# K/V projection of a fused transformer block: one float32 matmul against three fp32r passes over split halves

## The chip, the cores and the metric

The kernel runs on the 8 cores of one Trainium2 chip. Each core takes one half (128 tokens) of one of four sequences, with no exchange between cores. The metric is device time in microseconds of the slowest core; the median of the runs is what is compared. Engines: PE (TensorE; PEld is its weight load), DVE (VectorE), ACT (ScalarE), POOL (GpSimd), SP (SyncE, here only the queue that issues loads).

## The reference

```python
x = x + 0.5 * ffn(layernorm(x))          # effective weight W + B@A, per-column norm and magnitude
x = x + attn(layernorm(x))
x = x + 0.5 * ffn(layernorm(x))

def attn(h):                              # 256 tokens, HID 512, 32 query heads, 8 K/V heads, D 128
    q, k, v = h @ Wq, h @ Wk, h @ Wv      # Wk and Wv: 512 x 1024, in 8 groups of 128 columns
    g = k
    qs, ks = softmax(q), softmax(k)       # over the head dimension
    gs = log_sigmoid(g) / 16
    o_lin = gla_scan(qs, ks, v, gs)       # gated linear attention
    y = sliding_window_attn(rope(q), rope(k), v)   # window 64
    return bf16(0.5 * y + 0.5 * o_lin) @ Wo
```

## The kernel before

A core holds two tiles of 128 tokens, `OWN` and `PAST` (its own half and the one ahead of it). After a first FFN and two layernorms, the turned activations lie in `xT` (128 x 4 k-tiles x 2 x 128). The attention then runs over 8 units (`UNITS`), one for each K/V head with its four query heads. For each unit three weight blocks are loaded: `wkv_raw` (Wk and Wv of the head side by side, 128 x 4 x 256, 512 KB), `wq_raw` and `wo_raw` (1 MB each), each in two buffers.

`project_kv` (L323 to L334, the matmul itself is L331) makes K and V of a unit: for each of the two token tiles, four matmuls with an `xT` block as the stationary operand and 256 columns of `wkv_raw` as the moving one, accumulated in `kv_bank`. The profile shows each float32 matmul as two MATMUL records with two weight loads. In all that is 8 units x 2 tiles x 4 = 64 matmuls, 128 records. ACT copies the bank to `kv` (`copy_kv`, L515), from where K goes to the rope, the softmax and the gates.

The work is software-pipelined by hand. The order of each engine's program is the order of the code, and all waits are semaphores:

- PE in iteration `u`: turn rope(K) (L366, L367), `project_kv(u + 1, OWN)`, turn rope(q) (L375), `project_kv(u + 1, PAST)`, window scores (L387), turn the softmaxes (L394, L400), half of `project_q(u + 1)` (L317), one matmul of the output projection (L350), the linear scores (L417, which wait for `qg` and `kg` of DVE), and then the rest: L422, L317, L342, L429, L350, the turn of `mix` (L437), L350, L446, L450. The output projection in iteration `u` is that of unit `u - 1`; its last matmul raises `out_made`.
- ACT in iteration `u`: `krT`, `o_bf`, `qrT` (L576), the two exponentials of the gates `dec` (L582, L583, which raise `gates_made`), `copy_kv(u + 1)`, the exponentials of the scores (L589), `exp_k`, `k2`, `krawT`, `state`, `mT`, `soften`, `exp_q`.
- DVE in iteration `u`: the masked scores (L795), then `qg` (L803, waits for `gates_made`) and `kg` (L811, L812), then `vmix`, `prepare_k(u + 1)`, `linm`, `mix` and the preparation of unit `u + 1`.
- POOL in iteration `u`: `widen_o(u - 1)`, `rope_k`, `rope_q`, `scale_k`, `scale_q` of unit `u + 1`.
- SP issues in iteration `g`: `load_wkv(g + 2)`, `load_wq(g + 2)`, `load_wo(g + 1)`. The last waits for `out_made` of unit `g - 1`, and everything behind it in the queue waits with it:

```python
            def load_wkv(g):
                if g >= 2:
                    sp.wait_ge(kv_made, g - 1)
                sp.dma_start(wkv_raw[g % 2][:, :, :], wkv[g]).then_inc(wkv_in[g % 2], 16)
            def load_wo(g):
                if g >= 2:
                    sp.wait_ge(out_made, g - 1)
```

The loads of units 2 and 3 stand ahead of the first wait for `out_made` in this queue. After that, the block `wkv_raw` of unit `g`, for `g` from 4 to 7, is issued behind `wo_raw` of unit `g - 2` near the end of iteration `g - 3`, with `wq_raw` right behind it, and `project_kv(g)` reads it in iteration `g - 1`.

Two other places matter. Before the loop, `copy_norm(1, t)` on ACT (L484) copies the turned second layernorm to `xT`, and `project_q(0)` and `project_kv(0)` follow it. Elsewhere in the kernel one matmul already takes fp32r operands: the low-rank product of the FFN weight (L291, `lora_r`, 128 x 512).

Of the kernel before, what the change touches and what calls it, by code (L numbers as in the profile page):

```python
# [11 lines left out]
P = 128  # L12
# [56 lines left out]
def layer_program(nc, xs, wq, wkv, wo, fwT, lora, mag, consts, out):  # L69
    ctx = ExitStack()  # L70
    with ctx:
# [23 lines left out]
        xn = [sb(f"xn{i}", [P, HID]) for i in range(HALVES)]  # L95
        xT = sb("xT", [P, KT, HALVES, P])
        stat = sb("stat", [P, HALVES, 6])
        meanvar = sb("meanvar", [P, HALVES, 2])
        rstd = sb("rstd", [P, HALVES])

        wq_raw = [sb(f"wq_raw{i}", [P, KT, QW]) for i in range(QBUF)]
        wkv_raw = [sb(f"wkv_raw{i}", [P, KT, 2 * D]) for i in range(2)]
        wo_raw = [sb(f"wo_raw{i}", [P, GRP, HID]) for i in range(2)]
        lora_split_sb = sb("lora_split_sb", [P, 2, HID], F32R)
# [57 lines left out]
        x_in, wq_in, wkv_in, wo_in = sems("x_in"), sems("wq_in", QBUF), sems("wkv_in"), sems("wo_in")  # L162
        linm_cleared = sem("linm_cleared")
        ident_in, tables_in, lora_in, mag_in, fw_in = (
# [37 lines left out]
        def _(sp):  # L202
# [5 lines left out]
            def load_wkv(g):  # L208
                if g >= 2:

                    sp.wait_ge(kv_made, g - 1)
                sp.dma_start(wkv_raw[g % 2][:, :, :], wkv[g]).then_inc(wkv_in[g % 2], 16)
# [31 lines left out]
        def _(pe):  # L244
# [9 lines left out]
            def ffn(r, t):  # L254

                pe.wait_ge(xT_made[r], tile_count(r, t))
                for k in range(KT):
                    if r == 0 and t == OWN:
                        pe.wait_ge(eff_made, k + 1)
                    mm = pe.matmul(ffn_bank[t][:, :], xT[:, k, t, :], effT[:, k, :], start=k == 0, stop=k == KT - 1)  # L260
                mm.then_inc(ffn_made, 1)

            def sum_squares():
# [42 lines left out]
            def project_q(u, parts):  # L306
# [8 lines left out]
                for k in parts:  # L315
                    first, last = k == 0, k == KT - 1
                    mm = pe.matmul(q_bank[:, :], xT[:, k, OWN, :], wq_raw[u % QBUF][:, k, :], start=first, stop=last)  # L317
                if last:
                    mm.then_inc(q_made, 1)

            def project_kv(u, tiles=(OWN, PAST)):
                if u == 0:
                    pe.wait_ge(ffn_scaled, 2)  # L323
                else:
                    pe.wait_ge(kv_copied, u)
                pe.wait_ge(wkv_in[u % 2], 16 * (u // 2 + 1))
                for t in tiles:
                    if u == 0:
                        pe.wait_ge(xT_made[1], tile_count(1, t))
                    for k in range(KT):  # L330
                        mm = pe.matmul(kv_made_in[:, t, :, :], xT[:, k, t, :], wkv_raw[u % 2][:, k, :],  # L331
                                       start=k == 0, stop=k == KT - 1)
                if tiles[-1] == PAST:
                    mm.then_inc(kv_made, 1)  # L334
# [145 lines left out]
        def _(act):  # L480
            def copy_norm(r, t):
                act.wait_ge(xn_turned[r], tile_count(r, t))
                turned = norm_bank[t][:, :].rearrange("p (k t) -> p k t", k=KT)
                act.activation(xT[:, :, t, :], turned, ACT.Copy).then_inc(xT_made[r], 1)  # L484

            def copy_norm_halves():

                for half in range(2):
                    act.wait_ge(xn_turned[2], half + 1)
                    act.activation(xT[:, half * KT // 2:(half + 1) * KT // 2, OWN, :],  # L490
                                   norm_bank[half][:, 0:HID // 2].rearrange("p (k t) -> p k t", k=KT // 2), ACT.Copy)\
                       .then_inc(xT_made[2], 1)

            act.dma_start(lora_sb[0:STACK, :, :], lora).then_inc(lora_in, 16)
# [8 lines left out]
            act.wait_ge(scale_spread, 1)  # L503
            act.activation(colscale[:, :], spread_bank[:, :], ACT.Copy).then_inc(scale_made, 1)
            copy_norm(1, OWN)
            copy_norm(1, PAST)

# [59 lines left out]
            for u in range(UNITS):  # L567
# [11 lines left out]
                if last:  # L579
                    copy_o(u - 1)  # L580
                act.wait_ge(dec_made, u + 1)
                act.activation(dec[u % 2][:, 0:KEYS], dec[u % 2][:, 0:KEYS], ACT.Exp, scale=-1.0 / GATE_NORM)  # L582
# [36 lines left out]
        def _(dve):  # L619
# [37 lines left out]
            def add_square(k):  # L657
# [4 lines left out]
                dve.tensor_tensor(effsq[0], effsq[0], effsq[k], ALU.add).then_inc(squares_added, 1)  # L662

            dve.memset(lora_sb[STACK:P, :, :], 0.0).then_inc(lora_padded, 1)
            statistics(0, OWN)
# [26 lines left out]
            add_ffn(1, PAST)  # L692
            statistics(1, PAST)
            normalise(1, PAST)

# [79 lines left out]

            dve.memset(linm[:, 0:2, W:P], 0.0).then_inc(linm_cleared, 1)
            max_q(0)
            rotate_q(0)
# [84 lines left out]
        def _(pool):  # L863
# [24 lines left out]
            def scale_k(u):  # L888
# [97 lines left out]
```

## Time and profile before

| what | value |
|---|---|
| median of 3 runs | 174.52 us (174.2 to 174.95) |
| the profiled execution | 174.21 us |
| its span on the slowest core (core 1) | 172.3 us |
| spans of the 8 cores | 170.1 to 172.3 us |
| PE busy | 162.2 us (94%) |
| DVE busy | 104.8 us (61%) |
| ACT busy | 78.0 us (45%) |
| POOL busy | 41.2 us (24%) |
| DMA | 23.95 MB, 139 GB/s on average |

The span runs from a core's first instruction to its last; the profiled time is 1.9 us more, since it also holds what lies around the span. Busy shares are averages over the whole span. The chain of waits follows back from the last instruction to whatever released each step, so an engine that fills the chain is one that the end waits for. A time of landing is from the issue of a load to its semaphore.

### The profile page before, as it was taken

Reading aid. Unit: us, or ns where it says so; the run is one execution under the profiler, and the core shown is the slowest. Engines: PE = TensorE matmul, PEld = TensorE weight load, DVE = VectorE, ACT = ScalarE, POOL = GpSimd, SP = SyncE. Lnnn points to the kernel's source line nnn. Section 1 sums busy time; section 2 is a strip of 40 time slices with the busy share of each in tenths; the row PEclk is TensorE's granted clock in tenths of the full one; section 3 lists DMA queues with packets and bytes.
Section 4 is the critical chain, followed back from the end, with each engine's and each line's share of the span. In section 5 each row is a group of like instructions: output and inputs, shape, how many; then the busy total and the mean of one; then the engine's idle time right before and its main releaser. Section 6 shows DMA issues by size and latency. Waiting matters only on the chain.

```text
span 172.3 us, 2566 instructions; the slowest of 8 cores (170.1 to 172.3 us)
## 1 busy us (share of the span) xinstructions
PE 162.2 (94%) x762; PEld 115.3 (67%) x762; DVE 104.8 (61%) x341; ACT 78.0 (45%) x277; POOL 41.2 (24%) x53
## 2 busy tenths in 40 slices
PE   7559799989999999999999999999999999899993
PEld 7544536768588558766865796588558766668672
DVE  2399166448896867477577729862865577760222
ACT  2005201175685646546563746274646546634010
POOL 1030211152145116114401441052116014301010
PEclk9969879999999999999999999999999999999999
DMA  4989970029970005910880197029406000500001
GB/s 97 253 255 311 372 278 2 6 67 287 376 246 4 0 0 184 350 76 0 272 333 10 30 280 302 0 91 350 169 0 243 6 0 17 228 4 0 0 0 61
DMA packets 5165, 23.95 MB, mean 139 GB/s; under 512 B 704, under 2 KB 1088, under 8 KB 3104
## 3 DMA queue, kind: packets, MB, share of 16 engines
q1 hardware_dynamic: 4752, 23.07, 39.0%
q10 hardware_dynamic: 400, 0.72, 1.5%
q8 instruction: 6, 0.10, 0.2%
q14 instruction: 7, 0.06, 0.1%
HBM read 23.53 MB, written 0.26 MB: 138 GB/s over the span
## 4 chain that ended last, share of the span: by engine, by line
PE 78%; issue 10%; DMA 4%; DVE 4%; POOL 3%; ACT 1%; POOLq 0%; DVEq 0%
PE bank L317 16%; PE bank L331 16%; PE bank L350 10%; PE bank L260 5%; DMA x<-xs_dram 4%; PE bank L417 4%; PE bank L387 4%; PE bank L446 3%; PE bank L450 3%; PE bank L394 2%; PE bank L375 2%; PE bank L437 2%; PE bank L291 1%; PE bank L342 1%; PE bank L472 1%
## 5 line engine op out<-in xcount | busy, mean ns | idle before, releaser
L350 PE MATMUL bank<-wo_raw,o_wide 128*128 128x512 f32 x64 | 31.0, 594 | 0.0
L317 PE MATMUL bank<-wq_raw,xT 128*128 128x512 f32 x64 | 30.2, 594 | 0.0
L331 PE MATMUL bank<-wkv_raw,xT 128*128 128x256 f32 x128 | 30.1, 379 | 0.0
L331 PEld LDWEIGHTS bank<-wkv_raw,xT 128*128 128x128 f32 x128 | 23.2, 190 | 3.0 <-issue 0.5
L795 DVE CUSTOM_DVE_ANT_0 sc<-bank,cst 128x128 f32<-128x128 f32 x32 | 7.5, 288 | 19.9 <-PE bank L387 19.9
L875 POOL TENSOR_TENSOR rc_q<-rc_q,rs_q 128x512 f32<-128x512 f32 x8 | 10.3, 1292 | 35.8 <-DVE rs_q L715 35.8
L589 ACT ACTIVATE sc<-sc,scmin 128x128 f32<-128x128 f32 x32 | 12.4, 389 | 9.6 <-DVE scmin L795 9.6
L350 PEld LDWEIGHTS bank<-wo_raw,o_wide 128*128 128x128 f32 x64 | 11.0, 191 | 8.4 <-issue 8.1
L317 PEld LDWEIGHTS bank<-wq_raw,xT 128*128 128x128 f32 x64 | 10.9, 190 | 7.9 <-issue 7.6
L880 POOL TENSOR_TENSOR rc_k<-rc_k,rs_k 128x256 f32<-128x256 f32 x8 | 5.8, 726 | 38.9 <-DVE rs_k L729 38.9
L281 PEld LDWEIGHTS bank<-ones 128*128 128x128 f32 x72 | 11.6, 241 | 2.5 <-issue 1.4
L281 PE MATMUL bank<-ones 128*128 128x128 f32 x72 | 12.0, 327 | 1.0 <-POOL ones L864 1.0
L885 POOL TENSOR_TENSOR es_q<-es_q,erec_q 128x512 f32<-128x512 f32 x8 | 9.9, 1241 | 10.3 <-DVE erec_q L737 10.3
L484 ACT ACTIVATE xT<-bank 128x512 f32<-128x512 f32 x4 | 2.4, 597 | 20.5 <-PE bank L251 20.5
L525 ACT ACTIVATE es_q<-bank,nmax_q 128x128 f32<-128x128 f32 x32 | 11.2, 362 | 0.6 <-DVE rs_q L715 0.6
L417 PEld LDWEIGHTS bank<-kg,qg 128*128 128x128 f32 x64 | 8.2, 191 | 3.5 <-issue 2.9
L836 DVE SCALAR_TENSOR_TENSOR mix<-sc,srec,linm 128x128 f32<-128x128 f32 x32 | 9.2, 347 | 1.7 <-DVE linm L825 1.6
L609 ACT ACTIVATE mT<-bank 128x512 f32<-128x512 f32 x8 | 4.8, 598 | 10.0 <-PE bank L437 9.9
L387 PE MATMUL bank<-krT,qrT 128*128 128x128 f32 x64 | 8.5, 276 | 0.7 <-ACT qrT L576 0.7
L387 PEld LDWEIGHTS bank<-krT,qrT 128*128 128x128 f32 x64 | 8.3, 191 | 1.3 <-ACT qrT L576 0.9
L260 PE MATMUL bank<-effT,xT 128*128 128x512 f32 x16 | 8.9, 707 | 0.0
L870 POOL TENSOR_TENSOR rstd<-meanvar,minus_half 128x1 f32<-128x1 f32 x5 | 3.1, 616 | 23.5 <-DVE meanvar L634 23.5
(114 smaller groups left out, 297.1 us busy)
## 6 DMA issues: line engine op xcount, KB each, us to landing
wq_raw<-wq_dram SPq DMA_DIRECT2D x8, 1024.0 KB, 10.5
wo_raw<-wo_dram SPq DMA_DIRECT2D x8, 1024.0 KB, 7.1
wkv_raw<-wkv_dram SPq DMA_DIRECT2D x8, 512.0 KB, 8.6
effT<-fwT_dram SPq DMA_DIRECT2D x4, 256.0 KB, 8.3
cst<-consts_dram SPq DMA_DIRECT2D x1, 512.0 KB, 13.8
lora_sb<-lora_dram ACTq DMA_DIRECT2D x1, 384.0 KB, 6.7
x<-xs_dram SPq DMA_DIRECT2D x1, 256.0 KB, 6.5
x<-xs_dram ACTq DMA_DIRECT2D x1, 256.0 KB, 8.4
```

The costliest lines, as they stand in the source:

```text
L260: mm = pe.matmul(ffn_bank[t][:, :], xT[:, k, t, :], effT[:, k, :], start=k == 0, stop=k == KT - 1)
L281: pe.matmul(idle[:, 0:P], ones[:, :], ones[:, :], start=True, stop=True)
L317: mm = pe.matmul(q_bank[:, :], xT[:, k, OWN, :], wq_raw[u % QBUF][:, k, :], start=first, stop=last)
L331: mm = pe.matmul(kv_made_in[:, t, :, :], xT[:, k, t, :], wkv_raw[u % 2][:, k, :], start=k == 0, stop=k == KT - 1)
L350: mm = pe.matmul(out_bank[:, :], o_wide[u % 2][:, h, :], wo_raw[u % 2][:, h, :], start=False, stop=u == UNITS - 1 and h == GRP - 1, skip_g ...
L387: mm = pe.matmul(score_bank[:, r * P:(r + 1) * P], qrT[:, n, 2 * hp:2 * hp + 2, :].rearrange("p h t -> p (h t)"), krT[:, WIN_KEYS[n], :], ...
L417: mm = pe.matmul(lin_bank[:, r * P:r * P + LIN_COLS[n]], qg[:, n, 2 * hp:2 * hp + 2, :].rearrange("p h t -> p (h t)"), kg[:, LIN_KEYS[n]], ...
L525: a = act.activation(es_q[u % 2][:, h, :], q_bank[:, h * D:(h + 1) * D], ACT.Exp, bias=nmax_q[u % 2][:, h:h + 1], accum_out=esum_q[u % 2][ ...
L589: a = act.activation(sc[:, r, :], sc[:, r, :], ACT.Exp, scale=-1.0, bias=scmin[:, r:r + 1], accum_out=ssum[:, r:r + 1])
L836: m = dve.scalar_tensor_tensor(out=mix[:, r, :], in0=sc[:, r, :], scalar=srec[:, r:r + 1], in1=linm[:, r, :], op0=ALU.mult, op1=ALU.add)
L875: pool.tensor_tensor(rc_q[i][:, :, :], rc_q[i][:, :, :], rs_q[i][:, :, :], ALU.add).then_inc(q_roped, 1)
L885: pool.tensor_tensor(es_q[i][:, :, :], es_q[i][:, :, :], erec_q[i][:, :].unsqueeze(2).to_broadcast([P, GRP, D]), ALU.mult).then_inc(q_scal ...
```

## The change

The K/V projection alone is done in three fp32r passes. The weights and the activations are each split into a high half (the value rounded to fp32r) and a low half (the rest), and the product is high x high + high x low + low x high. The other matmuls stay float32.

- Weights, once for each unit: ACT makes `wkv_hi` (one Copy of 128 x 1024), POOL makes `wkv_lo` (one subtraction of 128 x 1024). `split_wkv(0)` and `split_wkv(1)` stand ahead of the loop; in iteration `u` from 0 to 5 both engines run `split_wkv(u + 2)`.
- Activations, once: ACT writes `xT_own` (for Q) and `xT_hi`; DVE writes `xT_lo` (`rest_norm`, one subtraction of 128 x 512 for each token tile).
- The load of `wkv_raw` waits for `wkv_lo_made` in place of `kv_made`; its place in SP's queue is the same.

```diff
@@ SP
             def load_wkv(g):
                 if g >= 2:
-                    sp.wait_ge(kv_made, g - 1)
+                    sp.wait_ge(wkv_lo_made, g - 1)
                 sp.dma_start(wkv_raw[g % 2][:, :, :], wkv[g]).then_inc(wkv_in[g % 2], 16)
@@ PE
+            def three(dst, a_hi, a_lo, b_hi, b_lo, start, stop):
+                pe.matmul(dst, a_hi, b_hi, start=start, stop=False)
+                pe.matmul(dst, a_hi, b_lo, start=False, stop=False)
+                return pe.matmul(dst, a_lo, b_hi, start=False, stop=stop)
...
-                pe.wait_ge(wkv_in[u % 2], 16 * (u // 2 + 1))
+                pe.wait_ge(wkv_hi_made, u + 1)
+                pe.wait_ge(wkv_lo_made, u + 1)
                 for t in tiles:
                     if u == 0:
-                        pe.wait_ge(xT_made[1], tile_count(1, t))
+                        pe.wait_ge(xT_hi_made, tile_count(1, t))
+                        pe.wait_ge(xT_lo_made, tile_count(1, t))
                     for k in range(KT):
-                        mm = pe.matmul(kv_made_in[:, t, :, :], xT[:, k, t, :], wkv_raw[u % 2][:, k, :],
-                                       start=k == 0, stop=k == KT - 1)
+                        mm = three(kv_made_in[:, t, :, :], xT_hi[:, k, t, :], xT_lo[:, k, t, :],
+                                   wkv_hi[u % 2][:, k, :], wkv_lo[u % 2][:, k, :], k == 0, k == KT - 1)
@@ ACT
             def copy_norm(r, t):
...
+                if t == OWN:
+                    act.activation(xT_own[:, :, :], turned, ACT.Copy).then_inc(xT_made[r], 1)
+                act.activation(xT_hi[:, :, t, :], turned, ACT.Copy).then_inc(xT_hi_made, 1)
...
+            def split_wkv(g):
+                act.wait_ge(wkv_in[g % 2], 16 * (g // 2 + 1))
+                if g >= 2:
+                    act.wait_ge(kv_made, g - 1)
+                act.activation(wkv_hi[g % 2][:, :, :], wkv_raw[g % 2][:, :, :], ACT.Copy).then_inc(wkv_hi_made, 1)
...
+            split_wkv(0)
             copy_norm(1, OWN)
+            split_wkv(1)
             copy_norm(1, PAST)
...
                 if last:
                     copy_o(u - 1)
+                if u + 2 < UNITS:
+                    split_wkv(u + 2)
                 act.wait_ge(dec_made, u + 1)
@@ DVE
+            def rest_norm(t):
+                dve.wait_ge(xT_hi_made, tile_count(1, t))
+                dve.tensor_tensor(xT_lo[:, :, t, :], norm_bank[t][:, :].rearrange("p (k t) -> p k t", k=KT),
+                                  xT_hi[:, :, t, :].bitcast(F32), ALU.subtract).then_inc(xT_lo_made, 1)
@@ POOL
+            def split_wkv(g):
+                pool.wait_ge(wkv_hi_made, g + 1)
+                pool.tensor_tensor(wkv_lo[g % 2][:, :, :], wkv_raw[g % 2][:, :, :], wkv_hi[g % 2][:, :, :].bitcast(F32),
+                                   ALU.subtract).then_inc(wkv_lo_made, 1)
...
             for u in range(UNITS):
                 if u >= 1:
                     widen_o(u - 1)
+                if u + 2 < UNITS:
+                    split_wkv(u + 2)
                 if u + 1 < UNITS:
                     rope_k(u + 1)
```

On ACT, in the first iteration of the loop, the program before reads as follows (L576 is `qrT`, L582 and L583 the gates, L515 `copy_kv`).

```order
L572 ACTIVATE krT<-bank 128x192
L576 ACTIVATE qrT<-bank 128x4x2x64
L582 ACTIVATE dec<-dec 128x320
L583 ACTIVATE dec<-dec 128x128
L515 ACTIVATE kv<-bank 128x512
```

The same place in the changed kernel, with what each row waits for (L517 is the new split):

```order
L599 ACTIVATE krT<-bank 128x192 [waits kr_turned]
L603 ACTIVATE qrT<-bank 128x4x2x64 [waits qr_turned]
L517 ACTIVATE wkv_hi<-wkv_raw 128x1024 [waits kv_made,wkv_in0]
L611 ACTIVATE dec<-dec 128x320 [waits dec_made]
L612 ACTIVATE dec<-dec 128x128
L542 ACTIVATE kv<-bank 128x512 [waits kv_made]
```

The split stands between `qrT` and the gates, and it waits for the load of the weights two units ahead. The same rows stand in iterations 1 to 5.

SP's program in the changed kernel, from the load of unit 2's K/V weights on (L218 is `load_wkv`, L224 `load_wq`, L229 `load_wo`):

```order
L218 DMA wkv_raw<-wkv_dram 128x1024 [waits wkv_lo_made]
L224 DMA wq_raw<-wq_dram 128x2048 [waits q_made]
L229 DMA wo_raw<-wo_dram 128x2048
L218 DMA wkv_raw<-wkv_dram 128x1024 [waits wkv_lo_made]
L224 DMA wq_raw<-wq_dram 128x2048 [waits q_made]
L229 DMA wo_raw<-wo_dram 128x2048 [waits out_made]
L218 DMA wkv_raw<-wkv_dram 128x1024 [waits wkv_lo_made]
```

Nothing moved in this queue; the last row shown is the load of unit 4, still behind a `wo_raw` load that waits for `out_made`.

## Rows read from the trace of the kernel before

**Rows 1.** Page, busy time of PE (us, share, instructions); span and clock of core 4.
```profile
PE 162.2 (94%) x762; PEld 115.3 (67%) x762; DVE 104.8 (61%) x341; ACT 78.0 (45%) x277; POOL 41.2 (24%) x53
...
core 4: 171.2 us, clock 0.989
```

**Rows 2.** Chain of waits, core 1, iteration 2: start us, us, engine, line, records.
```profile
65.96 0.11 PE bank L366
...
66.18 1.73 PE bank L331 x8
...
70.07 0.89 PE bank L387 x8
...
74.20 0.89 PE bank L417 x8
...
79.08 0.44 PE bank L437 x4
```

**Rows 3.** The same chain, core 1, before the loop.
```profile
12.51 0.85 PE bank L291 x2
13.36 3.56 PE bank L260 x8
...
20.58 4.96 PE bank L260 x8
```

**Rows 4.** Windows of 1 us, core 1: busy shares by engine, PE clock, DMA share, GB/s.
```profile
12.00:13.00 1.00, 1.00 (x5) 0.64 (x3) 1.00 (x2) 0.45 (x1) 0.55 (x1) 0.50 1.01 344
...
22.00:23.00 1.00, 1.00 (x3) 0.41 (x2) 0.93 (x3) 0.00 (x0) 0.00 (x0) 0.50 0.99 369
```

**Rows 5.** Timeline, core 1, iteration 2: start us, us, engine, line, operation.
```profile
64.64 0.43 SPq L212 DMA_DIRECT2D wkv_raw<-wkv_dram  x1
...
68.38 0.60 ACT L576 ACTIVATE qrT<-bank 128x512 f32<-128x512 f32 x1 [1.35 <-PE bank L375]
...
69.23 0.30 ACT L583 ACTIVATE dec<-dec 128x128 f32<-128x128 f32 x1
...
71.96 0.69 DVE L803 TENSOR_TENSOR qg<-bank,dec 128x512 f32<-128x512 f32 x1
...
72.83 0.28 DVE L812 TENSOR_TENSOR kg<-bank,dec 128x128 f32<-128x128 f32 x1
```

**Rows 6.** DMA, unit 4's `wkv_raw`, us to landing: cores 0, 1, 4, 5 in this order.
```profile
wkv_raw<-wkv_dram SPq DMA_DIRECT2D x1, 512.0 KB, 5.7
...
wkv_raw<-wkv_dram SPq DMA_DIRECT2D x1, 512.0 KB, 8.4
...
wkv_raw<-wkv_dram SPq DMA_DIRECT2D x1, 512.0 KB, 9.2
...
wkv_raw<-wkv_dram SPq DMA_DIRECT2D x1, 512.0 KB, 6.4
```

**Rows 7.** Timeline, issue of that load on cores 0, 4, 5 in this order.
```profile
62.47 0.43 SPq L212 DMA_DIRECT2D wkv_raw<-wkv_dram  x1
...
63.53 0.43 SPq L212 DMA_DIRECT2D wkv_raw<-wkv_dram  x1
...
63.02 0.43 SPq L212 DMA_DIRECT2D wkv_raw<-wkv_dram  x1
```

**Rows 8.** Page, groups of instructions: busy us, mean ns | idle before, releaser.
```profile
L875 POOL TENSOR_TENSOR rc_q<-rc_q,rs_q 128x512 f32<-128x512 f32 x8 | 10.3, 1292 | 35.8 <-DVE rs_q L715 35.8
...
L484 ACT ACTIVATE xT<-bank 128x512 f32<-128x512 f32 x4 | 2.4, 597 | 20.5 <-PE bank L251 20.5
```

**Rows 9.** Timeline and chain, core 1, iteration 0: the end of `kg`, the start of L417.
```profile
43.39 0.28 DVE L812 TENSOR_TENSOR kg<-bank,dec 128x128 f32<-128x128 f32 x1
...
43.89 0.99 PE bank L417 x8
```

**Rows 10.** Timeline, core 1: DVE L754 in iteration 1, and before iteration 2 beside POOL.
```profile
49.66 0.41 DVE L754 SCALAR_TENSOR_TENSOR lnk<-krawT,lnk 128x256 f32<-128x256 f32 x1
...
64.79 0.58 DVE L754 SCALAR_TENSOR_TENSOR lnk<-krawT,lnk 128x256 f32<-128x256 f32 x1 [0.99 <-ACT lnk L551]
```

More of the change, by code:

```diff
@@ L96, in layer_program @@
         xT = sb("xT", [P, KT, HALVES, P])
+        xT_own = sb("xT_own", [P, KT, P])
+        xT_hi = sb("xT_hi", [P, KT, HALVES, P], F32R)
+        xT_lo = sb("xT_lo", [P, KT, HALVES, P], F32R)
         stat = sb("stat", [P, HALVES, 6])
@@ L102, in layer_program @@
         wkv_raw = [sb(f"wkv_raw{i}", [P, KT, 2 * D]) for i in range(2)]
+        wkv_hi = [sb(f"wkv_hi{i}", [P, KT, 2 * D], F32R) for i in range(2)]
+        wkv_lo = [sb(f"wkv_lo{i}", [P, KT, 2 * D], F32R) for i in range(2)]
         wo_raw = [sb(f"wo_raw{i}", [P, GRP, HID]) for i in range(2)]
@@ L162, in layer_program @@
         x_in, wq_in, wkv_in, wo_in = sems("x_in"), sems("wq_in", QBUF), sems("wkv_in"), sems("wo_in")
-        linm_cleared = sem("linm_cleared")
+        wkv_hi_made, wkv_lo_made = sem("wkv_hi_made"), sem("wkv_lo_made")
+        xT_hi_made, xT_lo_made, linm_cleared = sem("xT_hi_made"), sem("xT_lo_made"), sem("linm_cleared")
         ident_in, tables_in, lora_in, mag_in, fw_in = (
@@ L316, in project_q @@
                     first, last = k == 0, k == KT - 1
-                    mm = pe.matmul(q_bank[:, :], xT[:, k, OWN, :], wq_raw[u % QBUF][:, k, :], start=first, stop=last)
+                    mm = pe.matmul(q_bank[:, :], xT_own[:, k, :], wq_raw[u % QBUF][:, k, :], start=first, stop=last)
                 if last:
@@ L483, in copy_norm @@
                 turned = norm_bank[t][:, :].rearrange("p (k t) -> p k t", k=KT)
-                act.activation(xT[:, :, t, :], turned, ACT.Copy).then_inc(xT_made[r], 1)
+                if r == 0:
+                    act.activation(xT[:, :, t, :], turned, ACT.Copy).then_inc(xT_made[r], 1)
+                    return
+                if t == OWN:
+                    act.activation(xT_own[:, :, :], turned, ACT.Copy).then_inc(xT_made[r], 1)
+                act.activation(xT_hi[:, :, t, :], turned, ACT.Copy).then_inc(xT_hi_made, 1)
             def copy_norm_halves():
@@ L693, in _ @@
             statistics(1, PAST)
+            rest_norm(OWN)
             normalise(1, PAST)
@@ L776, in _ @@
             dve.memset(linm[:, 0:2, W:P], 0.0).then_inc(linm_cleared, 1)
+            rest_norm(PAST)
             max_q(0)
@@ L907, in _ @@
             invert_root(1, OWN)
+            split_wkv(0)
             invert_root(1, PAST)
+            split_wkv(1)
             rope_q(0)
```

## The prediction, made before the changed kernel ran

> **What bounds the kernel now.** I read the busy times first: PE works 94% of the span, no other engine more than 61% [rows 1]. Then the chain of waits for one steady iteration [rows 2]: from 65.96 us on it holds PE work with no gap worth a number, so each microsecond taken off PE comes off the iteration, as long as nothing PE waits for comes due. Next I asked when each such input is ready [rows 5], and last when the loads land on each core [rows 6, 7], because the change makes ACT wait for one. An effect of over 0.5% (about 0.9 us) can be told from none here.
>
> **PE: the passes.** A group of 8 float32 records of 256 columns takes 1.73 us, 0.433 us for one matmul [rows 2]. Each becomes three fp32r passes. What does one cost? At 512 columns two fp32r matmuls took 0.85 us, 0.425 each [rows 3], at a granted clock of 0.50, the 1.2 GHz level [rows 4]: one column a cycle, so 256 columns at 2.4 GHz are 0.107 us. The trace has no fp32r matmul of 256 columns at the full clock; the nearest row in length is the window scores, 8 records of 128 float32 columns in 0.89 us, 0.111 us for a record that brings its own weight load [rows 2]. I take 0.111 us: 3 x 0.111 = 0.333, a gain of 0.099 us for each of the 64 matmuls, **6.4 us**. The lower bound for a pass is 0.107 us (6.9 us gained in all). The upper is the time of a float32 record of the same 256 columns, 1.73 / 8 = 0.216 us: 3 x 0.216 = 0.65 us, a loss of 0.216 x 64 = 13.8 us. I take the low end, as the fp32r row shows the rate of one column a cycle itself.
>
> In iteration 0 not all of it counts: L417 starts at 43.89, only 0.2 us after `kg` ends at 43.67 [rows 9], and `kg` hangs on the copy of K/V. That copy comes earlier by the 0.8 us of `project_kv(0)`, PE's arrival by 1.6 us (unit 1's half too). So about 0.7 us turns into a wait there (estimate): **5.7 us** remain.
>
> **ACT and POOL: the splits.** ACT's copy of 512 columns takes 597 ns, POOL's float32 operation 1292 ns [rows 8]; for 1024 columns the double bounds them, 1.2 and 2.6 us. I take 1.0 us on ACT before the next instruction can start, since consecutive ones overlap, and 2.5 us on POOL. Ahead of the loop both engines have idle time, and DVE's two subtractions lie beside PE's `project_q(0)`: nothing, at most 0.5 us if that cover is gone. In the loop the work alone also costs nothing: in iteration 2 ACT ends `qrT` at 68.98 and the gates at 69.53, while `qg` starts at 71.96 [rows 5]; 1.0 us fits in.
>
> **ACT: the new wait.** This is the main term. `split_wkv(u + 2)` stands in ACT's order between `qrT` and the gates and waits for the load of unit `u + 2`. For units 4 to 7 SP issues that load behind the `wo_raw` load, that is at the end of the iteration before: at 64.64, 1.32 us ahead of iteration 2's start at 65.96 [rows 5, 2]. Before, nobody needed it until the next iteration. It lands 8.4 us later on core 1 (9.2 on core 4, 6.4 on core 5, 5.7 on core 0) [rows 6], so on core 1 at 7.1 us into the iteration, while ACT comes to it at about 2.6 (68.98 is 3.0 in, less 0.4 saved by then). Queued behind it on ACT: both gates, the copy of K/V, the exponentials of the scores. Then, with l for the time of landing:
>
> - landing at l - 1.3; split 1.0; both gates 0.55 to 0.65; `qg` and `kg` on DVE 71.96 to 73.11, 1.15 [rows 5]; hand-overs about 0.1: `kg` is ready at l + 1.6.
> - PE comes to L417 at 74.20 - 65.96 = 8.24 before [rows 2], now at 8.24 - 0.8 = 7.4.
> - PE waits l + 1.6 - 7.4, close to **l - 5.75**: 0 at 5.7, 2.65 at 8.4, 3.45 at 9.2 us.
>
> Behind L417 nothing else comes due: PE's work from there to the turn of `mix` (74.20 to 79.08 [rows 2]) is moved by the same wait as ACT's and DVE's.
>
> There are four such iterations, 2 to 5. With landings as they are, core 4 would lose about 14 us. But I expect the landings to change. In each pair of cores the one that issues earlier lands early: core 0 issues at 62.47 and core 1 at 64.64, core 5 at 63.02 and core 4 at 63.53 [rows 7] (in each core's own time; that their spans start together is an assumption). The slow partner is slow because it overlaps the other's burst: with a lag of 2.2 us the landing is 8.4, with 0.5 us 9.2, a slope of 0.5 us for each us of lag. A wait on the late core adds to its lag, so the next landing is earlier. For core 4: first wait 3.45 us. A pause like that can bring the clock down: after PE's pause ahead of 19.25 us core 1 stood at 0.50 [rows 4], and the 8 records that took 3.56 us took 4.96 [rows 3]; I add 1.4 us once (bounds: 0, and 1.4 in each of four iterations). Its partner waits 0.65. The lag is then 4.7 us, the landing 7.2, the wait 1.5; then 0.75 and 0.4. Sum: 3.45 + 1.4 + 1.5 + 0.75 + 0.4 = **7.5 us**.
>
> The HBM Reference page of the Trainium skill (Specifications) says that two cores of a pair share its bandwidth, about 425 GB/s for one alone and 358 for each of both. By that the 1.5 MB up to this landing would differ by an estimated 0.7 us only, while the rows above differ by up to 3.5 us; overlap alone would then not explain the late core, and its landings would not recover, as in rival 1.
>
> **Sum.** Core 4's span: 171.2 [rows 1] - 5.7 + 7.5 = 173.0 us, now the slowest core. The profiled execution stood at 174.21 for a span of 172.3, so 1.9 more: 174.9. The median of the runs shown is 0.3 us above the profiled one: **175.2 us**, 0.4% over 174.52. This case reaches from 172.5 to 177.5 (no clock loss and early landings; two more clock losses).
>
> **Rivals.**
>
> 1. **The landings stay late (slower).** All four iterations pay l - 5.75. For it: the weights, the queue and the issue point are the same, and a core's landing may be its own property. Against it: core 1 with the larger lag already lands sooner than core 4. Core 4: 171.2 - 5.7 + 4 x 3.45 = 179.3, time 181.5. It decides as soon as l is above 7.2 on average: then four waits of 1.45 us eat the 5.7 us.
> 2. **PE never waits (faster).** The loads land at 5.7 us or sooner on all cores, or ACT's wait finds slack that I don't see. Then only the passes count: 172.3 - 5.7 = 166.6, and with 1.9 and 0.3 us 168.8. For it: half the cores are near that point. Against it: the other half have never been, in the rows read.
> 3. **Passes at the float32 record's rate (much slower).** 0.216 us each: 13.8 us lost, the loads gain cover by it; about 188. Against it stands the fp32r row [rows 3].
> 4. **POOL holds up DVE.** L754 took 0.58 us on DVE beside POOL's work, and 0.41 at another time [rows 10]. If the 2.5 us subtraction blocks DVE behind `kg`, `mix` comes late and PE waits for it as well: at most the 2.5 us of the subtraction less some 1 us of slack in each of four iterations, 6 us on top of the forecast in the worst case, some 178 in a middle one. The SBUF — State Buffer page of the Trainium skill (SBUF: two separate sides) speaks of an exclusive lock between GpSimd and a VectorE instruction with two SBUF inputs; by it `prepare_k` would wait for the subtraction's end, which agrees with the longer row in kind.
>
> **How the numbers follow.** Forecast 0.45, rival 1 0.25, rival 2 and what lies near it (168.5 to 172) 0.17, rival 3 0.05, rival 4 0.08. Faster by over 0.5% (under 173.65): rival 2, and 0.13 of the forecast's own spread, **0.30**. Within 0.5%: **0.22**, from the middle of the forecast. Slower: **0.48**, the forecast's upper part with rivals 1, 3 and 4. The range of 8 in 10 is **170 to 182 us**: it takes in the forecast's spread and rival 1, and leaves out the best of rival 2, rival 3 and rival 1 with a clock loss each time.
>
> **What would show it.** In the changed profile: 192 records of the three passes with starts 0.107 to 0.111 us apart; on ACT the split of units 4 to 7 preceded by a wait of 3 to 5 us put down to the DMA; on PE a wait at L431 (L417 before) of some 3 us in iteration 2, smaller in 3 to 5 on the late cores and near none on the early ones; spans that lie further apart than 170.1 to 172.3; a clock of 0.50 behind the first long wait. The forecast is wrong if passes start 0.2 us apart, if PE meets L431 without a wait in iteration 2 on the late cores, if the waits of iterations 3 to 5 are as long as the first, or if PE waits for `mix`.

## The result and the profile after

The changed kernel takes **186.3 us** (the middle of three executions, 186.16 to 187.08) against 174.62 us for the kernel before in the same comparison: a ratio of **1.066 [1.063, 1.070]**, 11.7 us slower. The forecast was 175.2 us and its range ended at 182. Here and in the experiments, executions in which one die stood at a clock near 0.83 (they take 190 us and more) are left out, among them one of 200.28 us of the changed kernel, with which its median is the 186.7 us that the expectations name; kernels with only two left carry no interval.

The page of the profiled execution, 186.16 us: the span of its slowest core, then busy times (us, share, instructions).

```profile
span 184.4 us, 2721 instructions; the slowest of 8 cores (172.5 to 184.4 us)
...
PE 163.9 (89%) x826; PEld 116.5 (63%) x826; DVE 115.9 (63%) x343; ACT 84.8 (46%) x286; POOL 60.0 (33%) x61
```

PE had been 94% busy [rows 1] and is now 89% busy in a longer span. Its busy time hardly grew (162.2 to 163.9 us); what grew is its waiting. The cores, 170.1 to 172.3 us before, now lie far apart, and the mean clock goes with it:

```profile
core 0: 172.5 us, clock 0.980
...
core 3: 184.4 us, clock 0.952
core 4: 180.4 us, clock 0.953
```

So first I cut core 3 at the start of each iteration (the first turn of `rope(K)` on PE, L380 now, L366 before) and did the same for core 0. The lengths in us, from the starts in the timelines:

| stretch | core 3 before | core 3 after | core 0 before | core 0 after |
|---|---|---|---|---|
| ahead of the loop | 37.18 | 42.16 | 35.86 | 39.06 |
| iteration 0 | 11.64 | 15.25 | 11.63 | 13.56 |
| iteration 1 | 16.14 | 15.96 | 16.14 | 15.96 |
| iteration 2 | 16.14 | 20.54 | 16.14 | 15.55 |
| iteration 3 | 16.14 | 16.54 | 16.15 | 15.54 |
| iteration 4 | 16.14 | 16.68 | 16.14 | 15.54 |
| iterations 5, 6 (each) | 16.14 | 15.54 | 16.14 | 15.54 |

Three things are in this table. The passes pay: 15.54 in place of 16.14 where nothing else happens. Iterations 2 to 4 cost something on core 3 and nothing on core 0: that is the wait I forecast. And before iteration 1 begins, **8.6 us** are lost on core 3 (4.98 + 3.61) and 5.1 on core 0 (3.20 + 1.93), of which the forecast had almost nothing. The timeline of core 3 ahead of the loop, after the change (start us, us, engine, line, operation, idle before and what ended it):

```profile
24.24 2.35 POOL L935 TENSOR_TENSOR wkv_lo<-wkv_raw,wkv_hi 128x1024 fp32r<-128x1024 f32 x1
24.31 2.56 DVE L670 TENSOR_SCALAR xn<-x,meanvar,rstd 128x512 f32<-128x512 f32 x1 [0.66 <-POOL rstd L908]
...
29.92 2.34 POOL L935 TENSOR_TENSOR wkv_lo<-wkv_raw,wkv_hi 128x1024 fp32r<-128x1024 f32 x1
29.99 2.55 DVE L670 TENSOR_SCALAR xn<-x,meanvar,rstd 128x512 f32<-128x512 f32 x1
32.60 0.66 PE L257 MATMUL bank<-cst,xn 128*128 128x128 f32 x4 [2.35 <-DVE xn L670]
33.09 3.10 PE L329 MATMUL bank<-wq_raw,xT_own 128*128 128x512 f32 x4
```

The same operation and what followed it in the kernel before, on the same core:

```profile
28.06 0.55 DVE L641 TENSOR_SCALAR xn<-x,meanvar,rstd 128x512 f32<-128x512 f32 x1 [0.66 <-POOL rstd L870]
...
28.66 0.66 PE L251 MATMUL bank<-cst,xn 128*128 128x128 f32 x4 [0.34 <-DVE xn L641]
29.16 1.88 PE L317 MATMUL bank<-wq_raw,xT 128*128 128x512 f32 x4
```

DVE's normalisation took 0.55 us and now takes 2.56 and 2.55; both times it starts 0.07 us behind POOL's subtraction and ends 0.28 behind its end. POOL comes to the subtraction exactly when its `rstd` has released that normalisation, so the two always meet. (On core 0 the second normalisation starts 0.06 us ahead of the subtraction, at 28.37 against 28.43, and takes 2.68 all the same.) PE turns `xn` next and idles 2.35 us in place of 0.34. On core 3 the clock then falls: the four matmuls of `project_q(0)` take 3.10 us, 1.88 before. In iteration 0 the same two engines meet again, now at the gates:

```profile
44.89 0.32 DVE L805 TENSOR_SCALAR dec<-G 128x192 f32<-128x192 f32 x1
45.02 2.39 POOL L935 TENSOR_TENSOR wkv_lo<-wkv_raw,wkv_hi 128x1024 fp32r<-128x1024 f32 x1 [1.17 <-ACT wkv_hi L517]
...
45.13 2.37 DVE L806 TENSOR_SCALAR dec<-G 128x128 f32<-128x128 f32 x1
...
49.78 1.28 PE L431 MATMUL bank<-kg,qg 128*128 128x64 f32 x8 [2.07 <-DVE kg L850]
```

`dec` (128 columns, 0.28 us before) takes 2.37; the exponentials, `qg` and `kg` hang on it, and PE waits 2.07 us at L431. Core 0 waits 2.05 us there (its iteration 0 is 2.08 us above the 11.48 of e2 below) and loses nothing more. On core 3 iteration 0 is another 1.7 us longer; the clock there (windows of 1 us: busy shares of PE, PEld, DVE, ACT, POOL, granted clock, DMA share, GB/s) falls to 0.50, the 1.2 GHz level, as it does ahead of the loop and in iteration 2, shown here:

```profile
35.00:36.00 1.00, 1.00 (x3) 0.35 (x2) 0.00 (x0) 0.00 (x0) 0.00 (x0) 0.50 0.07 16
87.00:88.00 1.00, 1.00 (x2) 0.34 (x1) 0.46 (x2) 0.00 (x0) 0.17 (x1) 0.50 0.00 0
```

The forecast wait, in iteration 2 of core 3 (SPq is the issue of the load):

```profile
72.21 0.43 SPq L218 DMA_DIRECT2D wkv_raw<-wkv_dram  x1
...
81.37 1.06 ACT L517 ACTIVATE wkv_hi<-wkv_raw 128x1024 fp32r<-128x1024 f32 x1 [5.11 <-DMA wkv_raw<-wkv_dram]
83.02 0.69 DVE L841 TENSOR_TENSOR qg<-bank,dec 128x512 f32<-128x512 f32 x1 [4.00 <-ACT dec L612]
84.22 1.56 PE L431 MATMUL bank<-kg,qg 128*128 128x64 f32 x8 [3.06 <-DVE kg L850]
85.80 3.10 PE L329 MATMUL bank<-wq_raw,xT_own 128*128 128x512 f32 x4
```

The load lands 9.1 us after its issue, the split and the gates follow, and PE waits 3.06 us; then L329 runs at the lower clock again (3.10 for 1.88). The waits of the whole execution on core 3 (us in total, times, longest):

```profile
ACT wkv_hi L517 <- DMA wkv_raw<-wkv_dram: 12.5, 4, 5.1
...
PE bank L431 <- DVE kg L850: 6.7, 4, 3.1
```

Four waits of PE: 2.07 in iteration 0, and 3.06, 0.73 and 0.87 in iterations 2 to 4. Last the passes, from the chain of waits (start us, us):

```profile
127.51 0.12 PE bank L271
127.63 0.12 PE bank L272
127.75 0.12 PE bank L273
127.87 0.12 PE bank L271
```

The starts are close to 0.12 us apart; nine intervals in iteration 0 of core 3 (43.10 to 44.17 us) give 0.119.

### The profile page after: what moved, and what is told of

Same layout as the page of the kernel before. It is cut to its first block and busy times, and to the rows that moved or that the text cites. A ratio compares the mean times of both kernels' runs of the same rounds, so it can differ in the third digit from the quotient of the medians.

```text
span 184.4 us, 2721 instructions; the slowest of 8 cores (172.5 to 184.4 us)
## 1 busy us (share of the span) xinstructions
PE 163.9 (89%) x826; PEld 116.5 (63%) x826; DVE 115.9 (63%) x343; ACT 84.8 (46%) x286; POOL 60.0 (33%) x61
## 5 line engine op out<-in xcount | busy, mean ns | idle before, releaser
L329 PE MATMUL bank<-wq_raw,xT_own 128*128 128x512 f32 x64 | 34.2, 661 | 0.0
L935 POOL TENSOR_TENSOR wkv_lo<-wkv_raw,wkv_hi 128x1024 fp32r<-128x1024 f32 x8 | 18.9, 2357 | 15.2 <-ACT wkv_hi L517 15.2
L913 POOL TENSOR_TENSOR rc_q<-rc_q,rs_q 128x512 f32<-128x512 f32 x8 | 10.4, 1294 | 35.0 <-DVE rs_q L752 35.0
L271 PE MATMUL bank<-wkv_hi,xT_hi 128*128 128x256 f32 x64 | 20.3, 317 | 0.0
L272 PE MATMUL bank<-wkv_lo,xT_hi 128*128 128x256 f32 x64 | 18.2, 285 | 0.0
L273 PE MATMUL bank<-wkv_hi,xT_lo 128*128 128x256 f32 x64 | 18.2, 284 | 0.0
L329 PEld LDWEIGHTS bank<-wq_raw,xT_own 128*128 128x128 f32 x64 | 12.2, 211 | 9.3 <-issue 9.0
L431 PEld LDWEIGHTS bank<-kg,qg 128*128 128x128 f32 x64 | 8.3, 197 | 11.5 <-DVE kg L850 10.5
L431 PE MATMUL bank<-kg,qg 128*128 128x64 f32 (+1 forms) x64 | 9.4, 292 | 6.7 <-DVE kg L850 6.7
L517 ACT ACTIVATE wkv_hi<-wkv_raw 128x1024 fp32r<-128x1024 f32 x8 | 8.4, 1055 | 12.5 <-DMA wkv_raw<-wkv_dram 12.5
L923 POOL TENSOR_TENSOR es_q<-es_q,erec_q 128x512 f32<-128x512 f32 x8 | 9.9, 1241 | 10.3 <-DVE erec_q L774 10.3
L272 PEld LDWEIGHTS bank<-wkv_lo,xT_hi 128*128 128x128 f32 x64 | 12.4, 194 | 0.5 <-issue 0.5
L271 PEld LDWEIGHTS bank<-wkv_hi,xT_hi 128*128 128x128 f32 x64 | 12.4, 193 | 0.5 <-issue 0.5
L273 PEld LDWEIGHTS bank<-wkv_hi,xT_lo 128*128 128x128 f32 x64 | 12.3, 192 | 0.0
```

What stands on the lines that cost most here:

```text
L271: pe.matmul(dst, a_hi, b_hi, start=start, stop=False)
L272: pe.matmul(dst, a_hi, b_lo, start=False, stop=False)
L273: return pe.matmul(dst, a_lo, b_hi, start=False, stop=stop)
L329: mm = pe.matmul(q_bank[:, :], xT_own[:, k, :], wq_raw[u % QBUF][:, k, :], start=first, stop=last)
L431: mm = pe.matmul(lin_bank[:, r * P:r * P + LIN_COLS[n]], qg[:, n, 2 * hp:2 * hp + 2, :].rearrange("p h t -> p (h t)"), kg[:, LIN_KEYS[n]], ...
L913: pool.tensor_tensor(rc_q[i][:, :, :], rc_q[i][:, :, :], rs_q[i][:, :, :], ALU.add).then_inc(q_roped, 1)
```

## The experiments

Two theories stood: **blocking** (POOL's subtraction holds up DVE, at the cost of what PE waits for there) and **load wait** (ACT's split waits for a late load), with the rival that one of them carries the whole loss and the other is hidden behind it. The medians of the kernel before were 174.56 us beside e1 to e4 and 174.69 beside e5 to e8.

### e1: the K/V loads one iteration earlier

```diff
+            load_wkv(2)
             for g in range(KVH):
                 if g + 2 < KVH:
-                    load_wkv(g + 2)
                     load_wq(g + 2)
+                if g + 3 < KVH:
+                    load_wkv(g + 3)
                 if g + 1 < KVH:
                     load_wo(g + 1)
```

> The changed kernel with one edit: SP issues the K/V weight load of unit g+3 ahead of the wo_raw load of unit g+1, so about one iteration earlier. Theory A (ACT's split waits for the load, and PE waits behind it at L431 only on the cores whose load lands late): the waits of ACT for wkv_raw go from 12.5 us on the slowest core to under 1, the L431 waits of iterations 2 to 5 vanish, all eight spans come within about 3 us of each other, every iteration from 2 to 6 takes 15.5 us, and the slowest core loses about 7 us: 177 to 180 us. Rival B (the loss in the loop is POOL's subtraction holding up VectorE, the load only coincides with it): the waits at L431 in iterations 2 to 5 stay, the time stays within 2 us of 186.7.

Measured: **179.2 us**, ratio 1.026 [1.022, 1.030], spans 172.9 to 177.4. ACT never waits for the DMA, and iterations 2 to 6 take 15.54 to 15.56 us on the slowest core (6) as on core 3. Of PE's waits at this place (here L433) one is left, that of iteration 0:

```profile
PE bank L433 <- DVE kg L852: 2.0, 1, 2.0
```

So the load wait is worth 7.1 us, and what remains above 174.6 has another cause.

### e2: the subtraction on few columns

```diff
+            for lo in wkv_lo:
+                pool.memset(lo[:, :, :].bitcast(F32), 0.0).then_inc(half_made, 1)
...
-                pool.tensor_tensor(wkv_lo[g % 2][:, :, :], ...
+                cols = slice(0, 2) if True else slice(0, 2 * D)
+                pool.tensor_tensor(wkv_lo[g % 2][:, :, cols], ...
```

> The changed kernel with POOL's subtraction shrunk from 256 columns to 2 in each k-tile for all eight units (the rest of wkv_lo is cleared once at the start, so the low half of the weights is left out of K and V). Waits, loads and PE's passes are as they were. Theory A (POOL's 2.35 us subtraction blocks VectorE instructions from SBUF to SBUF: normalise twice at 2.56 us for 0.55, and one of the dec steps at 2.37 for 0.28): these go back to 0.55 and 0.28, PE starts iteration 0 about 4 to 5 us earlier and iteration 1 about 6 to 8 us earlier on every core, and the time falls by 7 to 8 us to about 179. Rival B (normalise is slow for another reason, such as the extra copies on ACT, the rest_norm subtraction ahead of it or the memory it reads): the durations stay and the time falls by under 2 us.

Measured: **178.84 us**, ratio 1.025 [1.018, 1.031]. The timeline of core 0:

```profile
24.23 0.21 POOL L939 TENSOR_TENSOR wkv_lo<-wkv_raw,wkv_hi 128x8 fp32r<-128x8 f32 x1
24.30 0.55 DVE L670 TENSOR_SCALAR xn<-x,meanvar,rstd 128x512 f32<-128x512 f32 x1 [0.66 <-POOL rstd L911]
```

The normalisation is back at 0.55 us and iteration 0 at 11.48. ACT's waits for the load stay (core 4: 17.68 and 20.23 us for iterations 2 and 3). The subtraction's length is worth 7.5 us.

### e3: few columns for units 0 and 1 only

```diff
-                cols = slice(0, 2) if True else slice(0, 2 * D)
+                cols = slice(0, 2) if g < 2 else slice(0, 2 * D)
```

> As the run with small subtractions, but only for units 0 and 1, whose subtractions lie ahead of the loop (so the low half of these two units' weights is left out); units 2 to 7 have the full subtraction. Theory A: normalise goes back to 0.55 us, iteration 0 starts 4 to 5 us earlier, the VectorE instruction of 2.37 us in iteration 0 stays; the time falls by 4.5 to 5.5 us, to 181 to 182. If the loss ahead of the loop were made up later, the time would fall by under 2 us.

Measured: 181.15 and **180.85 us**, 5.3 less than the changed kernel. On core 0 the normalisation is short, but the third subtraction, full again, stretches the gates, and iteration 0 takes 15.23 us:

```profile
25.18 0.55 DVE L670 TENSOR_SCALAR xn<-x,meanvar,rstd 128x512 f32<-128x512 f32 x1 [0.66 <-POOL rstd L911]
...
40.23 2.41 POOL L939 TENSOR_TENSOR wkv_lo<-wkv_raw,wkv_hi 128x1024 fp32r<-128x1024 f32 x1 [1.16 <-ACT wkv_hi L517]
```

By the times, 5.3 of e2's 7.5 us lie ahead of the loop, which leaves 2.2 for iteration 0. Core by core iteration 0 costs more: 15.23 to 15.26 us on all eight cores, 3.75 above e2's 11.48, the wait of 2.07 us and a lower clock behind it. The difference of the times hides that, as the slowest core of e3 waited less for its loads: in the two profiled executions (181.15 us, and 180.5 for e2) its iterations 2 to 5 lie 7.0 us above 15.54 in all, those of e2's slowest core 10.0.

### e4: two subtractions in the kernel before

The kernel before, with two POOL subtractions of the same size on tensors that nobody else uses, behind the same two roots. POOL also clears these three tensors at the kernel's start (0.91 to 3.64 us); the two normalisations of the first layernorm, from 8.4 us on, keep their 0.55 and 0.54 us.

```diff
+            for t in extra:
+                pool.memset(t[:, :, :], 0.0).then_inc(extra_made, 1)
+            pool.wait_ge(extra_made, 3)
...
             invert_root(1, OWN)
+            pool.tensor_tensor(extra[2][:, :, :], extra[0][:, :, :], extra[1][:, :, :], ALU.subtract).then_inc(extra_made, 1)
+            pool.wait_ge(extra_made, 4)
             invert_root(1, PAST)
+            pool.tensor_tensor(extra[2][:, :, :], extra[0][:, :, :], extra[1][:, :, :], ALU.subtract).then_inc(extra_made, 1)
+            pool.wait_ge(extra_made, 5)
```

> The kernel before with nothing changed but two POOL subtractions of 128x1024 float32 on tensors of their own, at the two places ahead of the loop where the changed kernel has them (behind the two roots of the second layernorm). Theory A (lock): normalise of the second layernorm takes about 2.5 us twice instead of 0.55, the loop starts 3 to 5 us later, the time rises from 174.6 to 178 to 180. Rival B (not POOL's work): unchanged within 0.5 us.

Measured: **179.12 us**, ratio 1.027 [1.021, 1.033]. Core 6:

```profile
26.08 2.34 POOL L912 TENSOR_TENSOR extra<-extra 128x1024 f32<-128x1024 f32 x1
26.15 2.55 DVE L642 TENSOR_SCALAR xn<-x,meanvar,rstd 128x512 f32<-128x512 f32 x1 [0.66 <-POOL rstd L874]
```

Here no data pass from one engine to the other, and nothing else of the change is in the kernel: the subtraction beside the normalisation costs 4.6 us by itself. On every core it is 8.3 us from the start of the first of these normalisations to the end of the second; on core 3 of the kernel before it was 4.2. That settles the mechanism as one between the two engines.

### e7 and e8: another POOL operation in that place

Against e4, in both places (the end of each line, `.then_inc(extra_made, 1)`, is left out here):

```diff
-            pool.tensor_tensor(extra[2][:, :, :], extra[0][:, :, :], extra[1][:, :, :], ALU.subtract)
+            pool.memset(extra[2][:, :, :], 0.0)                        # e7
+            pool.tensor_copy(extra[2][:, :, :], extra[0][:, :, :])     # e8
```

> The kernel before with two POOL memsets of 128x1024 float32 (no SBUF input, one output) at the two places where the run with two subtractions had them. If VectorE's normalise is held up by POOL's reads, it takes 0.55 us here and the time is that of before; if by POOL's writes too, normalise lasts until the memset ends (about 1 us or more).

> The same with two POOL copies of 128x1024 float32 (one SBUF input). If any POOL instruction that reads SBUF holds normalise up, it ends just behind the copy (the copy should take 1.0 to 1.5 us) on both places; if only instructions with two SBUF inputs do, it takes 0.55 us.

Measured in one execution each: 176.69 and 176.35 us. e7, core 2:

```profile
26.23 0.95 POOL L912 MEMSET extra<- 128x1024 f32 x1
26.31 1.14 DVE L642 TENSOR_SCALAR xn<-x,meanvar,rstd 128x512 f32<-128x512 f32 x1 [0.66 <-POOL rstd L874]
```

and e8, core 1:

```profile
25.85 1.04 POOL L912 COPY extra<-extra 128x1024 f32<-128x1024 f32 x1
25.93 1.23 DVE L642 TENSOR_SCALAR xn<-x,meanvar,rstd 128x512 f32<-128x512 f32 x1 [0.66 <-POOL rstd L874]
```

The normalisation again ends 0.27 or 0.28 us behind POOL's operation, on all eight cores of both runs, whether that operation reads SBUF or only writes it. Its length follows POOL's, so what counts is how long POOL's instruction lasts.

### e6: twice as many passes, of half the columns

```diff
-                    for k in range(KT):
-                        mm = three(kv_made_in[:, t, :, :], ...
+                    for c in range(2):
+                        cols = slice(c * D, (c + 1) * D)
+                        for k in range(KT):
+                            mm = three(kv_made_in[:, t, c, :], ...
```

> The changed kernel with each fp32r pass of 256 columns done as two passes of 128 columns (K and V apart), 384 passes for 192. The passes of 256 columns came 0.119 us apart, not 0.107 to 0.111. Theory C (the weight load of an fp32r pass sets the pace): passes of 128 columns also come 0.119 us apart, so project_kv takes twice as long, 2.9 us for 24 passes, and the core loses about 23 us. Rival D (columns plus a fixed part): passes of 128 columns come about 0.06 to 0.07 us apart and the time hardly moves. Rival E (fp32r falls to a slower rate under 256 columns): over 0.2 us apart.

Measured: 200.19 us in one execution. Two starts of iterations on core 1:

```profile
109.61 0.27 PE L382 MATMUL bank<-cst,rc_k 128*128 128x128 f32 x1
...
127.63 0.27 PE L382 MATMUL bank<-cst,rc_k 128*128 128x128 f32 x1
```

An iteration takes 18.02 us, 2.48 more than 15.54, with 48 passes in place of 24. The 24 took 24 x 0.119 = 2.86; the 48 then take 5.34, 0.111 each, and their starts in the timeline (22 intervals from 109.89 to 112.34 us) are 0.111 apart too. Half the columns save 0.008 us. That 0.111 is a floor: the linear scores, float32 records of 64 columns, took 0.89 us for 8 (L417 [rows 2]), 0.111 each, as did the window scores with 128 (L387). Every record has its own weight load (762 of each [rows 1]), which is most likely the floor. At 256 columns the columns themselves would take 0.107 us, just under it, so these runs don't say which of the two makes up the 0.119; nor would a slower rate at 128 columns show above the floor.

Theory C's 23 us did not come: the time is 13.9 us above the changed kernel's. The longer passes cover the load waits, of which none over 0.3 us is left, and the wait at L433 in iteration 0 (12.56 us) is gone too. Seven spans lie at 189.9 to 193.3 us and one at 198.4; that core stood at a granted clock of 0.50 from 44 to 56 us, and its iteration 0 took 16.58 us.

### e9: the wait alone, in the kernel before

```diff
+                if u + 2 < UNITS:
+                    act.wait_ge(wkv_in[u % 2], 16 * ((u + 2) // 2 + 1))
                 act.wait_ge(dec_made, u + 1)
```

> The kernel before with a single added wait: in iterations 0 to 5 ACT waits, between qrT and the gates, for the K/V load two units ahead; no split, no fp32r. By the chain of the prediction without the split (landing at l - 1.3, gates 0.65, qg and kg 1.15, hand-overs 0.1; PE at L417 at 8.24) PE waits l - 7.6 us: 1.6 us at 9.2, 0.8 at 8.4, nothing on early cores. Slowest core 1 to 4 us later than before: 175.5 to 178.5. If ACT's wait did not reach PE: 174.6.

Measured: 178.56 and 178.12 us, at the upper end of the expected range; the kernel before beside it 173.99 to 175.62. On core 6 iterations 2 to 4 take 17.46, 17.02 and 18.51 us, the rest from iteration 1 on 16.14. PE waits there, with no split in the kernel:

```profile
75.03 1.16 PE L417 MATMUL bank<-kg,qg 128*128 128x64 f32 x8 [1.05 <-DVE kg L814]
```

The three loads landed in 8.7, 8.2 and 9.7 us, and PE waited 1.05, 0.61 and 2.10 us: l - 7.6 each time within 0.1, so the prediction's chain of waits gives these three waits. One line of waiting costs some 4 us. That the split's own time and PE's earlier arrival make it more in the changed kernel is the prediction's argument; no run takes them apart.

### e5: loads early, and the subtractions where they meet nobody

```diff
@@ SP: as in e1
@@ ACT
+            split_wkv(0)
             copy_norm(0, PAST)
...
-            split_wkv(0)
-            copy_norm(1, OWN)
             split_wkv(1)
+            copy_norm(1, OWN)
@@ DVE
+            rest_wkv(0)          # wkv_lo of unit 0, behind rowscale
             add_ffn(0, OWN)
...
+            rest_wkv(1)          # wkv_lo of unit 1, behind the memset of linm
             rest_norm(PAST)
@@ POOL
                 pool.wait_ge(wkv_hi_made, g + 1)
+                if g == 2:
+                    pool.wait_ge(dec_made, 1)
...
-            split_wkv(0)
             invert_root(1, PAST)
-            split_wkv(1)
```

> The full computation of the changed kernel with its splits placed elsewhere: K/V loads issued one iteration earlier (as in the run with early loads); the first two low halves of the weights are subtracted on VectorE in its idle time (behind rowscale, and behind normalise of the PAST tile), their high halves one step earlier on ACT; in iteration 0 POOL's subtraction waits for dec_made. Theory A (load wait + POOL's subtraction blocking VectorE + the clock falls behind both explain the whole loss): normalise takes 0.55 us, iteration 0 takes about 11.5 to 12.5 us, iterations 2 to 6 take 15.5 us, no pause of PE over 1 us in the loop, and the time is that of before less 0.6 us for each of six iterations and some 1 us at the start: 169.5 to 172 us. Rival B (something else in the change costs as well, such as the longer ACT or the extra VectorE work): above 174 us.

Measured: **170.66 us** (170.41 to 170.75), ratio 0.977 [0.974, 0.979], spans 166.4 to 169.0: faster than both kernels. Core 0, ahead of the loop and in iteration 0:

```profile
20.39 1.22 DVE L703 TENSOR_TENSOR wkv_lo<-wkv_raw,wkv_hi 128x1024 fp32r<-128x1024 f32 x1
...
25.63 0.55 DVE L672 TENSOR_SCALAR xn<-x,meanvar,rstd 128x512 f32<-128x512 f32 x1 [0.66 <-POOL rstd L916]
...
41.56 2.36 POOL L945 TENSOR_TENSOR wkv_lo<-wkv_raw,wkv_hi 128x1024 fp32r<-128x1024 f32 x1 [2.03 <-DVE dec L816]
...
42.17 0.69 DVE L849 TENSOR_TENSOR qg<-bank,dec 128x512 f32<-128x512 f32 x1
...
43.23 0.76 DVE L861 COPY vmix<-kv 64x128 f32<-64x128 f32 x1
43.37 1.16 PE L433 MATMUL bank<-kg,qg 128*128 128x64 f32 x8
```

DVE does the same subtraction in 1.22 us for which POOL takes 2.36. The one that stays on POOL in iteration 0 starts when the gates' inputs are made; `qg` beside it keeps its 0.69 us, and only the copy to `vmix` is stretched (0.76, 0.21 in the changed kernel's iteration 0), for which PE does not wait. Iteration 0 takes 11.84 us, iteration 1 15.78, the rest 15.54.

### e10: e5 with the K/V loads back in their place

> The run with moved splits (170.7 us), but with the K/V loads back at the changed kernel's place in SP's queue. It leaves the load wait as the only cost, so it measures the 7.5 us term of the prediction by itself. Theory A (the wait shrinks as late cores fall back behind their partners): the first wait at PE's linear scores in iteration 2 is 2.5 to 3.5 us on the late cores, later ones are shorter, the early cores lose under 1.5 us, and the slowest core loses 5 to 8 us: 175.5 to 178.5 us. Rival (landings are a core's own property and stay late): four waits of 2.5 to 3.5 us, 181 or more.

Measured: 175.22, 177.94, 178.28 and 182.79 us. These spread more than other kernels do. As I read it, the slowest core is one whose loads land late, and which one that is changes from one execution to the next (core 0, 1 or 3 in three of these); so I read a span of costs from them and no mean: 4.6 to 12.1 us above e5. Two of the four lie in the expected range and one in that of the rival. In the profiled execution core 7 had the longest wait, above the expected 2.5 to 3.5 us,

```profile
75.61 2.08 PE L431 MATMUL bank<-kg,qg 128*128 128x64 f32 x8 [3.78 <-DVE kg L856]
```

and had 21.18 us for iteration 2, while core 4 had a span of 166.3, as short as the shortest in e5. The slowest, core 0, waited 2.47, 0.84 and 2.02 us. Loads and subtractions are separate causes: from 186.3 the early loads alone take 7.1 us (e1) and both edits together 15.6 (e5), which leaves 8.5 for the moved splits; the middle of these four executions, 178.1, is 8.2 below 186.3, though with their spread that agrees only roughly.

## Why the prediction was wrong

**The step that failed** is the one on the splits: "Ahead of the loop both engines have idle time, and DVE's two subtractions lie beside PE's `project_q(0)`: nothing, at most 0.5 us if that cover is gone." It asked whether POOL had time for the work, and not what ran on DVE meanwhile. It cost 4.6 us (e4) to 5.3 (e3), and the same in iteration 0 another 2.1 us on the cores that kept their clock and 3.75 on the others (e3). For the gates the text had the instructions and their place in the order, and priced the split there only on ACT. With 7.5 us in all (e2) it weighs about as much as the load wait, and without it the range would have held.

**Rival 4 had the mechanism in the wrong place.** It saw DVE's longer row beside POOL [rows 10], but looked behind `kg`, where PE waits for nothing in between: in iteration 2 the copy to `vmix` does take 0.85 us in place of 0.21, and costs nothing. Its two rows did not differ as it said, either: the one of 0.41 us lies beside POOL's work too, but there DVE had started first (49.66 us, POOL at 49.75), and it was POOL's operation that grew, to 1.44 us from 1.27. The operations that counted were the two normalisations, which start within 0.09 us of POOL's operation on every core of the changed kernel, e4, e7 and e8, and the 128 columns of `dec` in iteration 0. The sentence I drew from the Trainium skill (SBUF — State Buffer, SBUF: two separate sides) was that of VectorE instructions with two SBUF inputs, which the normalisation, with one, is not. The section Who interferes with whom on the same page of the Trainium skill says that `tensor_scalar` can enter a mode that takes the shared ports, and that of such an instruction and one of GpSimd the later to issue is fully blocked; this case's trace agrees, with 0.55 us becoming 2.56. Taken to every DVE instruction that stands beside `L935` in the order, it would have given two times 2 us ahead of the loop.

**The load wait** was right in mechanism and place, and close in size. First wait 3.06 us on core 3 against l - 5.75 = 3.35 for its landing of 9.1. The sum forecast for a late core was 7.5 us, with 1.4 of it for the clock; on core 3 iterations 2 to 5 take 5.00 + 1.00 + 1.14 + 0 = 7.1 us more than 15.54, 1.9 of the 5.00 beyond the wait itself. e1 gives 7.1 too. That the sums agree so well is partly luck: the later waits were 0.73, 0.87 and 0 us where 1.5, 0.75 and 0.4 stood, and the clock cost more than its term.

**That landings recover** (against rival 1) held on the late cores of the profiled execution: core 3 landed in 9.1, 6.8, 7.0 and 5.7 us for units 4 to 7, where the kernel before had 9.0, 8.3, 10.4 and 8.5. It is no rule: core 4 of e2 landed in 8.0, 8.8, 7.0 and 7.8 us and lost most in iteration 3, and core 6 of e9 in 8.7, 8.2, 9.7 and 5.9, with its longest wait in iteration 4. The prediction also gave what the pair's share of bandwidth in the Trainium skill (HBM Reference, Specifications) would make of it, an estimated 0.7 us and no recovery. The rows show up to 3.4 us and a recovery; but the late core differs between executions, and the recovery is not steady, so my reading by the partner's lag remains an argument that no run here isolated.

**The passes** were mis-sized: 0.119 us and not 0.111, so 0.60 us saved in an iteration and not 0.8. e6 and [rows 2] show records of 128 and of 64 columns at the same 0.111 us, so below 256 columns the rate of a column a cycle, which I took from the fp32r row, sets nothing; what adds the last 0.008 is open. Iteration 1 gained only 0.18 us, and 0.36 in e5; on core 0 PE waits 0.19 us there for POOL's scaled softmax (L923), which it does not in e5, and the rest is open. From the lengths without waits, 0.15 + 0.18 + 5 x 0.60 = 3.3 us lie in the loop where 5.7 was forecast for the whole.

**Rivals 2 and 3** fell, though rival 2 holds in part: cores 0, 2 and 5 hardly wait from iteration 1 on. **The clock** was priced once at 1.4 us. It fell at least three times on core 3 (ahead of the loop, in iterations 0 and 2), each behind a wait of 2 to 3 us, and core 0, behind an equally long wait in iteration 0, kept it at 1.00 and lost only the wait (13.56 against 11.48 us in e2). In iteration 0 of e3 it fell on all eight cores behind the same wait. I have no rule for which.

The sum from the runs: 174.6 + 4.6 (e4) + 3.8 (iteration 0, e3 against e2) + 7.1 (e1) - 3.3 = 186.8 us, against 186.3 measured. The slowest core is another one in each run, so it need not close better. On core 3 alone nothing is left over: 4.98 ahead of the loop, 3.61 - 0.18 + 4.40 + 0.40 + 0.54 - 1.20 in iterations 0 to 6 and 0.35 behind them make the 12.9 us between its spans of 171.5 and 184.4.

## What to carry to other kernels

An operation moved onto an idle engine is free only if you have gone through what runs beside it on its neighbours: for each new POOL instruction, list the DVE instructions that overlap it and ask who waits for them. An instruction released by the same event as the one it disturbs meets it every time. When an engine gets a new reader of a load, compare the landing with the new first use, and not with the old one: issuing it one iteration earlier was worth 7.1 us here, and the passes 3.3.

## What the hardware showed that I had not expected

- A DVE `tensor_scalar` from SBUF to SBUF takes 2.55 us for 0.55 beside a POOL subtraction of 2.35 us, 1.14 beside a memset of 0.95 and 1.23 beside a copy of 1.04. It ends 0.27 or 0.28 us behind POOL's end each time, which is less than its own 0.55 (the shorter one on `dec`, 0.28 us by itself, ends 0.09 behind); why is open. Started 0.06 us ahead of POOL it was held up as well.
- A DVE operation with one input from PSUM (`qg`, 0.69 us) keeps its time beside the same POOL subtraction.
- The subtraction of 128 x 1024 takes DVE 1.22 us and POOL 2.36.
- An fp32r pass takes 0.119 us with 256 columns and 0.111 with 128; float32 records of 128 and of 64 columns take 0.111 as well.
- A load of 512 KB, issued at the same place of the program, lands after 5.7 us on one core and 9.1 on another, and which core it is changes from one execution to the next.
